# Second graph layer: own parts, slot terms and target one-hots on GpSimd instead of VectorE

## The edit

Three pieces of work of every block go from VectorE to GpSimd: the copy of the own parts, the sum for the slot terms `q`, and the one-hots `Dh`, which are made in four instructions with one scalar per partition instead of one instruction. `own_parts` and `q` get three buffers each, `Dh` five. On GpSimd they stand ahead of the gathers: in step j the copy of block j-1, the terms and one-hots of block j-2, and then the gathers of block j. The new maximum is formed without the difference, so one wait between two small VectorE instructions falls away. The filler matmuls go from five to two a block.

```diff
-    own_parts = s.sb("own_parts", [128, CH, 6])
+    own_parts = [s.sb(f"own_parts{u}", [128, CH, 6]) for u in range(3)]
...
-    Dh, DT = [s.sb(f"Dh{u}", [128, CH, TP]) for u in range(3)], [s.sb(f"DT{u}", [TP, BLK]) for u in range(2)]
+    Dh, DT = [s.sb(f"Dh{u}", [128, CH, TP]) for u in range(5)], [s.sb(f"DT{u}", [TP, BLK]) for u in range(2)]
...
-    q = s.sb("q", [128, CH, NH])
+    q = [s.sb(f"q{u}", [128, CH, NH]) for u in range(3)]
...
             if j >= RING:
                 pool.wait_ge(*summed.at(j - RING + 1))
             elif j >= 2:
-                pool.wait_ge(*rows.at(j - 1))
+                pool.wait_ge(*turned.at(j - 1))
+            if j >= 1:
+                pool_parts(j - 1)
+            if j >= 2:
+                pool_slot_terms(j - 2)
+                pool_hot(j - 2)
             for c in range(CH):
                 pool.indirect_dma_start(out=hg[j % RING][:, c, :], out_offset=None, in_=g.HT,
...
+        pool_parts(NB - 1)
+        for j in range(NB - 2, NB):
+            pool_slot_terms(j)
+            pool_hot(j)
+
+    def pool_parts(j):
+        pool.wait_ge(*rows_in(j))
+        if j >= 3:
+            pool.wait_ge(*turned.at(j - 2))
+        pool.tensor_copy(own_parts[j % 3][:], hg[j % RING][:, :, HW + NH:HW + NH + 6]).then_inc(*rows.up())
+
+    def pool_hot(j):
+        if j >= 5:
+            pool.wait_ge(*summed.at(j - 4))
+        for c in range(CH):
+            pool.tensor_scalar(Dh[j % 5][:, c, :], g.iota_tp[:], g.rec[:, j * CH + c, 1:2], None,
+                               ALU.is_equal).then_inc(*hot.up())
+
+    def pool_slot_terms(j):
+        pool.wait_ge(*rows_in(j))
+        if j >= 3:
+            pool.wait_ge(*alpha.at(j - 2))
+        pool.tensor_tensor(q[j % 3][:], hg[j % RING][:, :, HW:HW + NH], rec(j)[:, :, 2:6], ALU.add).then_inc(*terms.up())
...
-        if j >= 3:
-            dve.wait_ge(*summed.at(j - 2))
-        dve.tensor_tensor(Dh[j % 3][:], g.iota_tp[:, None, :].to_broadcast([128, CH, TP]),
-                          rec(j)[:, :, 1:2].to_broadcast([128, CH, TP]), ALU.is_equal).then_inc(*onehot.up())
...
-        step(dve.tensor_tensor(over[j % 2][:], qm[:], M, ALU.subtract))
-        dve.scalar_tensor_tensor(M, over[j % 2][:], 0.0, M, ALU.max, ALU.add).then_inc(*newmax.up())
+        dve.tensor_tensor(over[j % 2][:], qm[:], M, ALU.subtract)
+        dve.tensor_tensor(M, qm[:], M, ALU.max).then_inc(*newmax.up())
...
-                dve_parts(j + 2)
-            dve_slot_terms(j)
...
-        keep_clock(g, g.PS[:, 5, 128:BLK], 5)
+        keep_clock(g, g.PS[:, 5, 128:BLK], 2)
...
     def pe_sum(j):
         pe.wait_ge(*scaled.at(j + 1))
+        pe.wait_ge(*hot.at(CH * (j + 1)))
```

More of the change, by code:

```diff
@@ L1552, in gnn1_blocks @@
     newmax, looked, alpha, expd = [s.sig(n) for n in ("newmax", "looked", "alpha", "expd")]
+    terms, hot = s.sig("slot_terms"), s.sig("source_hot")
     risen, scale, scaled = s.sig("risen"), s.sig("scaled"), s.sig("scaled_by_act")
@@ L1575, in sp_program @@
             if j >= 3:
-                sp.wait_ge(*onehot.at(3 * (j - 2)))
+                sp.wait_ge(*onehot.at(2 * (j - 2)))
             sp.dma_start(drow[j % 3][:], bcast(g.DROW[j * BLK:(j + 1) * BLK], 128)).then_inc(*loaded[j % 3].up(16))
@@ L1608, in dve_onehots @@
         dve.tensor_scalar(mb[:], drow[j % 3][0:TP], g.pcol[0:TP, :], NEG, ALU.not_equal, ALU.mult).then_inc(*onehot.up())
-        if j >= 3:
-            dve.wait_ge(*summed.at(j - 2))
-        dve.tensor_tensor(Dh[j % 3][:], g.iota_tp[:, None, :].to_broadcast([128, CH, TP]),
-                          rec(j)[:, :, 1:2].to_broadcast([128, CH, TP]), ALU.is_equal).then_inc(*onehot.up())
     def dve_largest(j):
         dve.wait_ge(*spread.at(j + 1))
-        dve.wait_ge(*onehot.at(3 * (j + 1)))
+        dve.wait_ge(*onehot.at(2 * (j + 1)))
         for h in range(NH):
@@ L1633, in dve_alpha @@
         dve.wait_ge(*looked.at(j + 1))
+        dve.wait_ge(*terms.at(j + 1))
         if j >= 2:
@@ L1636, in dve_alpha @@
         look = g.PS[:, 5, 0:CH * 8].rearrange("p (c k h) -> p c k h", c=CH, k=2)
-        step(dve.tensor_tensor(al[u][:], q[:], look[:, :, 0, :], ALU.add))
+        step(dve.tensor_tensor(al[u][:], q[j % 3][:], look[:, :, 0, :], ALU.add))
         step(dve.scalar_tensor_tensor(al[u][:], al[u][:], 0.2, al[u][:], ALU.mult, ALU.max))
@@ L1654, in dve_program @@
         dve.nop().then_inc(*selected.up())
-        dve_parts(0)
         dve_onehots(0)
-        dve_parts(1)
         tiles = {}
@@ L1662, in dve_program @@
             dve_new_max(j, tiles[j])
-            if j + 2 < NB:
-                dve_parts(j + 2)
-            dve_slot_terms(j)
             if j >= 2:
@@ L1678, in pe_turn @@
             pe.wait_ge(*rowsT.at(j))
-        pe.matmul(g.PS[0:3 * N4, 4, 0:128], own_parts[:].rearrange("p c n -> p (c n)").bitcast(BF16), g.identb[:],
+        pe.matmul(g.PS[0:3 * N4, 4, 0:128], own_parts[j % 3][:].rearrange("p c n -> p (c n)").bitcast(BF16), g.identb[:],
                   start=True, stop=True)
@@ L1711, in pe_sum @@
             for w in range(2):
-                ins = pe.matmul(bank(6 + w)[:, 0:HW // 2], Dh[j % 3][:, c, :],
+                ins = pe.matmul(bank(6 + w)[:, 0:HW // 2], Dh[j % 5][:, c, :],
                                 hg[j % RING][:, c, w * (HW // 2):(w + 1) * (HW // 2)],
```

## The program it belongs to

```python
h = (x @ W).reshape(n, H, C)                     # H = 4, C = 128
a_src = (h * att_src[None]).sum(-1)
a_dst = (h * att_dst[None]).sum(-1)
alpha = a_src[src] + a_dst[dst] + a_edge         # a_edge: from the edge attributes
alpha = leaky_relu(alpha, 0.2)
amax = segment_max(alpha, dst, num_segments=n)
ex = exp(alpha - amax[dst])
denom = segment_sum(ex, dst, num_segments=n)
msg = h[src] * (ex / (denom[dst] + 1e-16))[:, :, None]
out = segment_sum(msg, dst, num_segments=n) + bias   # then a batch norm
```

## Where the time went without the edit

| what | value |
|---|---|
| time, median of 3 | 2819.12 us |
| profiled execution: time / span | 2822.69 us / 2820.4 us |
| 901 to 1246 us (the blocks): TensorE busy | 323.80 us of 345 |
| the same: VectorE busy | 303.04 us |
| the same: ScalarE busy | 263.31 us |
| the same: GpSimd busy | 186.65 us |
| the same: granted TensorE clock, share of full speed | 0.97 |
| the same: DMA engines' mean busy share | 0.62 |

### Its profile

How to read it: one execution, slowest core, us unless ns; L and a number is a source line. 1 busy time by engine, 2 the same in 40 slices (tenths; PEclk the granted TensorE clock), 3 DMA queues, 4 the chain that set the end, 5 groups by cost and what they waited for, 6 DMA issues and landing times. The chain is left out here.

```text
span 2820.4 us, 31361 instructions
## 1 busy us (share of the span) xinstructions
PE 2419.9 (86%) x10813; PEld 1528.9 (54%) x10813; DVE 1595.1 (57%) x3667; ACT 830.5 (29%) x1868; POOL 592.4 (21%) x563
## 2 busy tenths in 40 slices
PE   3899966999966999985559999999999889959886
PEld 1356436999954777764434455445554434445442
DVE  9999544122344888875247997718963363531000
ACT  0056101111111777762112565015641100011000
POOL 0000443365403555520110000000000101012212
PEclk9899977999987999996779999999999999979998
DMA  5000543867744666634343653214541441369995
GB/s 140 1 1 20 154 137 129 274 201 247 257 109 125 169 172 173 170 73 164 109 148 115 221 188 106 83 65 150 190 136 37 152 144 47 135 228 369 367 360 191
DMA packets 155788, 440.93 MB, mean 156 GB/s; under 512 B 24797, under 2 KB 45005, under 8 KB 149776
## 3 DMA queue, kind: packets, MB, share of 16 engines
q1 hardware_dynamic: 117824, 344.70, 35.6%
q0 software_dynamic: 37808, 94.23, 12.9%
HBM read 394.74 MB, written 43.90 MB: 156 GB/s over the span
## 5 line engine op out<-in xcount | busy, mean ns | idle before, releaser
L2249 PE MATMUL psum<-x_res,HH 125*128 125x512 f32 (+1 forms) x960 | 349.8, 523 | 9.2 <-DVE x_res L2453 8.5
L2249 PEld LDWEIGHTS psum<-x_res,HH 125*128 125x128 f32 x960 | 180.9, 192 | 167.4 <-issue 145.3
L847 POOL DMA_INDIRECT recd<-edge_records,edge_slots x160 | 192.8, 1205 | 245.8 <-DVE Sh L653 165.0
L1586 POOL DMA_INDIRECT hg<-HT,srcidx x196 | 198.3, 1012 | 210.5 <-PE psum L1712 92.0
L1754 ACT ACTIVATE hg<-hg,ex 128x129 f32<-128x129 f32 x784 | 235.1, 389 | 1.6
L2239 PE MATMUL psum<-W,XO 128*125 128x512 f32 x480 | 210.3, 599 | 0.0
L1712 PE MATMUL psum<-hg,Dh 128*125 128x258 f32 x784 | 185.2, 389 | 2.1 <-ACT hg L1754 1.8
L1228 PE MATMUL psum<-xgT,w 128*128 128x187 f32 x1024 | 172.3, 328 | 3.0 <-DMA w<-in_L_ffn_w 2.8
L1228 PEld LDWEIGHTS psum<-xgT,w 128*128 128x128 f32 x1024 | 165.7, 193 | 7.7 <-DMA w<-in_L_ffn_w 4.7
L1237 PE MATMUL psum<-sums_room,w 128*128 128x187 f32 x1024 | 166.1, 322 | 0.0
L1237 PEld LDWEIGHTS psum<-sums_room,w 128*128 128x128 f32 x1024 | 162.9, 190 | 0.0
(11 more groups left out here) (567 smaller groups left out, 3997.4 us busy)
## 6 DMA issues: line engine op xcount, KB each, us to landing
w<-in_L_ffn_w SPq DMA_DIRECT2D x64, 1024.0 KB, 14.2
wd<-in_L_ffn_W_down SPq DMA_DIRECT2D x24, 2560.0 KB
MK<-CT SPq DMA_DIRECT2D x80, 625.0 KB, 3.8
wu<-in_L_ffn_W_up SPq DMA_DIRECT2D x8, 2730.0 KB, 19.6
wd_ahead<-in_L_ffn_W_down SPq DMA_DIRECT2D x6, 2560.0 KB
rows<-ROWS POOLq DMA_DIRECT2D x24, 625.0 KB, 7.3
w<-in_L_ffn_W SPq DMA_DIRECT2D x18, 512.0 KB
t<-in_L_ffn_tv_W SPq DMA_DIRECT2D x16, 512.0 KB
```

The costliest lines, as they stand in the source:

```text
L847: g.nc.gpsimd.indirect_dma_start(out=g.recd, out_offset=bass.IndirectOffsetOnAxis(ap=g.posi[:, c:c + 1], axis=0), in_=g.E8[:, c, :], in_of ...
L1586: pool.indirect_dma_start(out=hg[j % RING][:, c, :], out_offset=None, in_=g.HT, in_offset=bass.IndirectOffsetOnAxis(ap=g.srcidx[:, j * CH ...
L2249: return pe.matmul(flat[:, at:at + x1 - x0], HH[:, k, h * DH + c * 128:h * DH + c * 128 + 128], z[n % 4][:, x0:x1], start=(k == 0 and i < ...
```

## Measured

The edit cost 6.7% of the run time.

The kernel after takes 3007.27 us (median of 8 runs, 3000.0 to 3013.06) against 2818.53 us for the kernel before (8 runs): a ratio of 1.0668, 95% interval 1.0655 to 1.0681. It is 189 us slower. The profiled execution has a span of 3000.1 us.

What follows compares the result with a forecast made beforehand. GpSimd's serial loop was to bound the kernel: issues 3.8, landing 3.7, one-hots 1.2, copy and terms 0.4, gaps 0.4, in all 9.5 us against 6.92, 125 us over 48 blocks. Forecast 2942 us, between 2900 and 3000; slower 0.94.

Steps and rivals of the forecast that it cites:

- this loop: GpSimd issues a block's four gathers, then its copy waits until all have landed before the next issues: 9.5 us a block.
- the sum of the loop: One turn on GpSimd, from issues to gaps: 9.5 us a block, 2.6 more than 6.92, 125 us over 48 blocks.
- the landing: Gathers on GpSimd: 3.7 us taken, from 3.3 at least and 4.3 in the median, with the queue empty at the start.
- the four one-hots: On GpSimd: 0.30 us each, the time of a 125x125 GpSimd operation, 1.2 us a block together.
- the gaps: In GpSimd's loop, counted apart from the gaps inside the issue steps: 0.4 us a block.
- The clock: TensorE idles nearly 4 us a block with fewer fillers; a lower granted clock would lengthen its 5.8 us of work.
- The other side: If the copy seldom waited for the landing, GpSimd needs 7.0 us, or 6.2 with cheaper operations; kernel about 2785 us.
- VectorE's savings: On VectorE, besides the one-hots' 0.8 us: another 0.4 us a block for the copy, slot terms and one wait.
- The period of 5.8 to 6.0 us: VectorE's possible time per block with the one-hots, copy, slot terms and one wait taken from it, against 6.92 us.

## Review

### Why the direction was right and the time outside the range

**Main cause, forecast and shown.** GpSimd copies the own parts of a block right after issuing its gathers, so in its program order it waits for their whole landing before it can issue the next ones. In the kernel after, the copy waited 163.1 us in all, 3.3 us a block. This exposed landing is the main part of the 189 us lost. Adding only that wait to the kernel before, with nothing moved, made it 2897.63 us, 81 us slower (in its turn of 8.69 us, 0.72 us is the late start of the first gather behind the wait, and not landing); putting GpSimd's work behind the gathers in the kernel after, with nothing else changed, brought 3007.27 us down to 2850.5 us, which takes back 157 of the 189 us. The rest is the moved work itself, above all the one-hots. The prediction named this loop and its parts. The Trainium skill, page "PSUM — Partial Sum Buffer", section "Engine vs sequencer instructions", says that the queues of ScalarE, VectorE and GpSimd are strictly first in, first out; both runs agree with it.

**The step that missed: the sum of the loop, 9.5 us against 11.10 measured.** The prediction added up one turn of GpSimd's loop: the issues, the landing, the four one-hots, the copy and the slot terms, and the gaps. Two of its terms were too small.

- The four one-hots were put at 1.2 us, from a GpSimd operation of 125x125 elements that took 0.30 us. They take 2.34 us, 0.59 each (589 to 621 ns over all 196). The row used was another kind of instruction, an affine select, and not a comparison with one scalar per partition. This is 1.14 us a block, 55 us over 48 blocks. Putting the one-hots back on VectorE, with the order unchanged, shortened the block by 2.2 us and the kernel to 2899.47 us.
- The landing was put at 3.7 us from the last issue, since the queue would be empty. The median over all gathers was indeed 3.7 to 3.8 us, but the copy waits for the last of four, and it started 4.28 us after the last issue in the mean, between 3.74 and 5.99. A median hides these longer ones, and the loop pays for each. This is 0.58 us a block, 28 us over 48.

The gaps were 0.2 us smaller than put, and the period before is 7.12 us over the stage where 6.92 was used. With the measured terms the loop is 11.03 us, and 48 x (11.03 - 7.12) = 188 us; the measured change is 189 us. The median lies 7 us above the range of 2900 to 3000 us. The one risk to its size that the prediction named was the clock, and not a term of the loop.

On the landing the Trainium skill, page "DMA: Bandwidth & Descriptors", section "Anatomy of one DMA — SWDGE (gpsimd) path", fits 2.0 us plus the bytes at 436 GB/s. One gather is 128 rows of 526 numbers of 4 bytes, 269 KB, so by that page an estimate is 2.6 us. The trace does not agree: 3.7 us in the median, of which 0.95 is the issuing instruction itself, and 4.28 from the last of four to the copy behind it. Up to four gathers are under way at once here, which the estimate leaves out.

**The clock: a real effect, off the path.** The prediction named a lower granted clock as a risk to its size. It came: 0.81 of full speed in the middle of the stage, a mean of time at 2.4 and time at 1.2 GHz, and the weight loads of a block's sum took 5.03 us in a slow block where they took 3.34 before. But TensorE then still waited 2.95 us for GpSimd's copy, and GpSimd never for TensorE. With five fillers again the clock was 0.81 to 0.83 and the time 3002.39 us; with the copy behind the gathers and the one-hots back on VectorE it was 1.00 with two fillers; and with nothing but the wait for the landing added to the kernel before, it fell to 0.90 with all five. So the lower clock followed from the slower pace. That it did not lengthen the loop is read from the waits; no run had the slow loop at the full clock.

**The other side was priced too low.** The prediction said that without the wait GpSimd would need 7.0 us a block, or 6.2 with cheaper operations, and the kernel would end at about 2785 us. That time goes with the 6.2 only: 7.0 us a block is no gain on 6.92. With the wait out of the loop GpSimd needed 7.91 us, since the one-hots took 2.34 us here too, and the kernel took 2850.5 us. Even in a good order, this much work on GpSimd makes it the engine that paces.

**VectorE's savings came out near the forecast, in part by chance.** The copy, the slot terms and one dropped wait were put at 0.4 us a block. With the gathers first and the one-hots back on VectorE, its period was 6.48 us against 6.92 in one turn of each kernel, 6.56 against 7.12 over the stage, and the kernel took 2790.74 us, 28 us less than before. In these turns, half of the 0.44 us has another source. In the kernel before, the first reduction waits for the one-hots to end, as they raise the semaphore that it waits for, and starts 0.81 us after they start. The change gives them a semaphore of their own, and the reduction starts 0.59 us after them. The three savings themselves let VectorE begin the rescaling of the sums 3.43 us after the first reduction, where it was 3.86. Of these 0.43 us, 0.24 are left at the first sum of the exponents, which waits for TensorE's look-up. The period of 5.8 to 6.0 us without the one-hots was never seen, because GpSimd paced in every kernel that had them.

### What to carry to other kernels

- On an engine that issues transfers, ask of every wait which transfer it is for. A consumer of block j-1 placed between the issues of j-1 and j puts the whole landing into the loop, and the ring of six buffers did not help; placed behind the issues of j, it cost no idle time here, and that order alone was worth 157 us.
- Before work moves to an engine that looks half idle (GpSimd was busy 187 of 345 us), write its new loop in program order with the issue gaps, and price each operation by a row of the same instruction. A row of another kind with nearly the same shape was wrong by a factor of two. Price a wait by the mean of the last transfer that it waits for, and not by the median of all (4.28 against 3.7 us here).
- When a clock or a busy share falls beside a slower time, look who waits for whom before blaming it: TensorE's lower clock here was a consequence, and it came back with the pace.

### What the runs showed of the hardware

- GpSimd's comparison of 128x125 numbers with one scalar per partition takes 0.59 us, and four of them 2.34 us; VectorE does all 128x500 in one instruction in 0.66 us. Each took 589 to 621 ns in the kernel after, while VectorE worked and while it waited, so work beside them is not what makes them slow. Nor is it a fixed cost of every instruction: GpSimd's copy of 128x24 takes 0.20 us. The Trainium skill, page "GPSIMD Engine Reference", section "4.1 Engine selection", calls operations with one input roughly line-rate on GpSimd; the trace does not agree for this one.
- Small operations on GpSimd did slow at times: the copy of 128x24 took 202 to 203 ns in the kernel after, up to 456 ns with the gathers first, and up to 625 ns with the one-hots back on VectorE and nothing else changed. One such copy, of 0.45 us, ran beside VectorE's 125x512 compares. That the two engines get in each other's way there was not tested.
- Consecutive indirect gathers of one block mostly stood about 1.26 us apart, start to start, 0.95 busy and 0.30 of gap, in the kernel before and in the kernel after. In the kernel after, the first two of a turn, behind the one-hots, were about 1.35 us apart, and in the kernel before a few steps took up to 1.5 us.
- A gather right behind the wait for a landing started 0.72 us after VectorE's copy that waited for the same landing, in the kernel before with that wait added (0.71 to 0.73 us between 900 and 1310 us). The cause is open.
